# A second pass whose norms, transposes, evacuations and weight gather are placed anew

**Profile.** The page is one execution under the profiler, slowest core; times in us unless marked ns, Lnnn a source line. Parts: engine busy times, 40 slices in busy tenths (PEclk is TensorE's granted clock), DMA queues, the critical chain, the costliest instruction groups (busy, mean ns, idle before and its releaser), DMA issues.

```text
span 1118.7 us, 20062 instructions; the slowest of 8 cores (1114.6 to 1118.7 us)
## 1 busy us (share of the span) xinstructions
PE 1065.9 (95%) x5967; PEld 547.2 (49%) x5967; DVE 737.4 (66%) x1833; ACT 416.2 (37%) x746; POOL 162.6 (15%) x256
## 2 busy tenths in 40 slices
PE   3879998999999999999999999999999999999885
PEld 1335544544454544555444445444554444555653
DVE  3346566667677766666667777666667676766566
ACT  2344433333333333333333333333333323337792
POOL 4011011111111111111111111111111111111000
PEclk9999999999999999999999999999999999999887
DMA  9999434355554443444545444444444554359368
GB/s 180 188 186 167 75 113 78 93 105 104 104 104 89 94 92 74 93 96 88 104 104 105 104 93 92 93 78 89 96 90 100 104 104 104 67 150 320 123 250 317
DMA packets 171769, 134.63 MB, mean 120 GB/s; under 512 B 146064, under 2 KB 146192, under 8 KB 169616
## 3 DMA queue, kind: packets, MB, share of 16 engines
q1 hardware_dynamic: 167904, 112.49, 42.9%
q0 software_dynamic: 3328, 20.71, 10.5%
q10 hardware_dynamic: 432, 0.14, 0.0%
HBM read 83.24 MB, written 31.46 MB: 103 GB/s over the span
## 4 chain that ended last, share of the span: by engine, by line
PE 87%; DMA 7%; DVE 2%; issue 2%; ACT 1%; POOL 1%; DVEq 0%; POOLq 0%; ACTq 0%
PE PA L481 55%; PE PA L501 19%; DMA w_sb<-wqkvg 6%; PE PO L572 2%; PE PO L558 2%; PE PO L561 2%; PE PT L511 2%; PE PS L545 1%; PE PA L756 1%; PE PA L776 1%; PE PS L756 1%; DMA wp_sb<-we_d,mask 1%; PE PO L776 0%; DMA x<-x 0%; POOL grs L390 0%
## 5 line engine op out<-in xcount | busy, mean ns | idle before, releaser
L481 PE MATMUL PA<-w_sb,zT 128*128 128x512 bf16 x2976 | 694.9, 380 | 3.2 <-DVE x L900 1.9
L481 PEld LDWEIGHTS PA<-w_sb,zT 128*128 128x128 bf16 x2976 | 288.3, 98 | 294.8 <-issue 6.0
L501 PE MATMUL PA<-wp_sb,aog 128*128 128x512 bf16 x992 | 219.3, 379 | 0.0
L1227 ACT ACTIVATE v_sb<-PA,dneg 128x256 bf16<-128x256 f32 x124 | 58.9, 475 | 331.3 <-PE PA L481 331.3
L942 DVE TENSOR_TENSOR sT<-PS,mask 128x512 bf16<-128x512 f32 x64 | 44.2, 691 | 170.0 <-PE PS L545 170.0
L501 PEld LDWEIGHTS PA<-wp_sb,aog 128*128 128x128 bf16 x992 | 97.0, 98 | 110.6
L1234 ACT ACTIVATE gate<-PA 128x512 bf16<-128x512 f32 x124 | 74.0, 597 | 141.7 <-PE PA L481 141.7
L870 DVE BATCH_NORM_STATS2 gst<-aog 128x6 f32<-128x256 bf16 x120 | 51.0, 425 | 80.5 <-ACT aog L1245 80.5
L935 DVE SCALAR_TENSOR_TENSOR U<-U,dc,PO 128x256 bf16<-128x256 bf16 x240 | 99.3, 474 | 2.0 <-PE PO L572 1.7
L1245 ACT ACTIVATE aog<-PO 128x512 bf16<-128x512 f32 x120 | 70.9, 592 | 0.8 <-PE PO L561 0.8
L885 DVE TENSOR_SCALAR aog<-aog,gmv,grs 128x256 bf16<-128x256 bf16 x240 | 64.1, 340 | 2.6 <-POOL grs L390 2.6
(11 more groups left out here) (214 smaller groups left out, 960.3 us busy)
## 6 DMA issues: line engine op xcount, KB each, us to landing
x<-x SPq DMA_DIRECT2D x29, 512.0 KB, 4.9
xp<-x SPq DMA_DIRECT2D x28, 512.0 KB, 3.6
w_sb<-wqkvg POOLq DMA_DIRECT2D x12, 1024.0 KB, 41.2
w_sb<-xp SPq DMA_DIRECT2D x24, 512.0 KB, 13.0
out<-w_sb SPq DMA_DIRECT2D x24, 512.0 KB, 3.0
tabq<-tabs SPq DMA_DIRECT2D x29, 256.0 KB, 3.9
tabk<-tabs SPq DMA_DIRECT2D x29, 256.0 KB, 4.0
wp_sb<-wproj POOLq DMA_DIRECT2D x4, 1024.0 KB, 16.9
```

The source lines that it names most:

```text
L481: mm = E.matmul(PA[n % 3][:], zT_of(t)[:, k * 128:(k + 1) * 128], w_sb[:, nb, k, :], start=(k == 0), stop=(k == KF - 1))
L501: mm = E.matmul(PA[n % 3][:], g, wp_sb[:, vt, h * 512:(h + 1) * 512], start=(vt == 0), stop=(vt == 15))
L1227: E.activation(v_of(t)[:, h * 256:(h + 1) * 256], PA[n % 3][:, 0:256], AF.Copy, scale=dneg[:, h:h + 1])
```

**Old kernel.**

| what | value |
|---|---|
| time, median of the runs | 1121.15 us |
| time of the profiled execution | 1120.25 us |
| span of the profiled execution, slowest core | 1118.7 us |
| spans of the eight cores | 1114.6 to 1118.7 us |
| TensorE busy, matmuls | 1065.9 us (95%) |
| VectorE busy | 737.4 us (66%) |
| ScalarE busy | 416.2 us (37%) |
| GpSimd busy | 162.6 us (15%) |
| HBM read, written | 83.24 MB, 31.46 MB |
| last matmul of the first layer's projection ends | 1031.36 us |

**Computes.**

```python
x = x + retention(layernorm(x))             # xpos rotation, 8 heads, decay, group norm, gate, W_proj
v = layernorm(x)                            # input of the feed-forward layer, per batch element
z = layernorm(v) * ln_g + ln_b              # [T, 1024]
z_bn = batchnorm(mean(z, axis=tokens))      # one vector for the whole batch element
probs = softmax(z_bn @ Wr + br)             # 8 experts
e = argmax(probs); gate = probs[e]          # one expert for the whole batch element
h = relu(z @ W_down[e] + b_down[e])         # 1024 -> 64
x = x + (h @ W_up[e] + b_up[e]) * gate      # 64 -> 1024
```

**Modification.**

- Of the 32 norms, tiles 0 to 7 go to ScalarE (as before), 8 to 19 to VectorE, and 20 to 31 to GpSimd, behind the gathers. VectorE does 8 to 12 inside the last iteration of the first pass, 13 to 19 between the steps of the choice; neither ScalarE nor VectorE has norms left in the loop.
- Four more buffers for normed tiles (14 for 10) and two more for transposed ones (18 for 16).
- On TensorE, the transposes of tiles 0 and 1 stand ahead of the column sums, straight behind the last projection; 13 tiles are transposed before the loop (11 before), with fewer `keep_busy` matmuls, and the rest at fixed groups of the loop (`TY_WITH`).
- The fetch of the expert's weights becomes two: W_down with b_down (128 rows of 2,052 bytes), then W_up with b_up (66 rows of 4,096 bytes). What needs only the first no longer waits for the second.
- The copy of W_up to bf16 is made in two halves, behind the first relu; a memset of two rows moves from VectorE to GpSimd.

The host code lays out the two weight arrays to match. The diff, without that and without the lists of names:

```diff
--- before.py
+++ after.py
@@ -66,11 +66,17 @@
 T_ORDER = t_order()
 T_SEQ = {what: n for n, what in enumerate(T_ORDER)}
 
-Z2_DVE = [8, 9, 10, 11, 12, 13, 14, 17, 21, 25, 29]
-Z2_ACT = [t for t in range(NT) if t not in Z2_DVE]
+Z2_DVE = list(range(8, 20))
+Z2_ACT = list(range(8))
+Z2_POOL = list(range(20, NT))
 
 HG = [(0,), (1,)] + [(t, t + 1) for t in range(2, NT, 2)]
 HG_OF = {t: g for g, tiles in enumerate(HG) for t in tiles}
+
+
+N_PRE = 13
+TY_WITH = {0: (14,), 1: (15,), 2: (16, 17), 3: (18,), 4: (19, 20), 5: (21,), 6: (22, 23), 7: (24,),
+           8: (25, 26), 9: (27,), 10: (28, 29), 11: (30,), 12: (31,)}
 
 
 def build_nc():
@@ -83,7 +89,8 @@
     d_ident = nc.dram_tensor("ident_d", [128, 128], BF16, kind="ExternalInput").ap()
     d_tri = nc.dram_tensor("tri_d", [128, 128], BF16, kind="ExternalInput").ap()
     d_cst = nc.dram_tensor("cst_d", [128, C_N], F32, kind="ExternalInput").ap()
-    d_we = nc.dram_tensor("we_d", [8 * 128, 1537], F32, kind="ExternalInput").ap()
+    d_wd = nc.dram_tensor("wd_d", [8 * 128, 513], F32, kind="ExternalInput").ap()
+    d_wu = nc.dram_tensor("wu_d", [8 * 128, 1024], F32, kind="ExternalInput").ap()
     d_xp = nc.dram_tensor("xp", [NT, 128, D], F32, kind="Internal").ap()
     d_out = nc.dram_tensor("out", [NT, 128, D], F32, kind="ExternalOutput").ap()
 
@@ -185,16 +192,17 @@
            + [wp_sb[:, 2 * (t - 24):2 * (t - 24) + 2, :].rearrange("p k n -> p (k n)").bitcast(F32)
               for t in range(24, 28)]
            + [x_sb[t % 4][:] for t in range(28, 32)])
-    z2 = [z_sb[:], qn[:], kn[:], rt1[:], rt2[:], qr[:], ao1[:, 0:1024], ao1[:, 1024:2048], kr[0][:], kr[1][:]]
-    NZ2 = 10
+    z2 = [z_sb[:], qn[:], kn[:], rt1[:], rt2[:], qr[:], ao1[:, 0:1024], ao1[:, 1024:2048], kr[0][:], kr[1][:],
+          kT[:], sT[:], U[:, 0:1024], U[:, 1024:2048]]
+    NZ2 = 14
     zt2 = [r[:, j // 2, (j % 2) * 1024:(j % 2 + 1) * 1024] for r in (v_sb, gate, aog) for j in range(4)]
-    zt2 += [zT[0][:], zT[1][:], U[:, 0:1024], U[:, 1024:2048]]
-    NZT = 16
+    zt2 += [zT[0][:], zT[1][:], tabq[:], tabk[:], tab1[:, 0:1024], tab1[:, 1024:2048]]
+    NZT = 18
     hT = [qT[0:66, j * 256:(j + 1) * 256] for j in range(4)]
     ggT_last = [tabq[:], tabk[:]]
-    we_f = wp_sb[:, 8:12, :].rearrange("p k n -> p (k n)").bitcast(F32)[:, 0:1537]
-    wd_f = we_f[:, 0:512]
-    wu_f = we_f[0:66, 512:1537]
+    we_f = wp_sb[:, 8:12, :].rearrange("p k n -> p (k n)").bitcast(F32)
+    wd_f = we_f[:, 0:513]
+    wu_f = we_f[0:66, 1024:2048]
     wd_bf = wp_sb[:, 12, 0:512]
     wu_bf = wp_sb[:, 13, :]
     bu_h = wp_sb[:, 14, :]
...
@@ -264,6 +272,8 @@
         return 16 * (t - 2)
 
     def z2_done(t):
+        if t in Z2_POOL:
+            return "z2p", Z2_POOL.index(t) + 1
         return ("z2d", Z2_DVE.index(t) + 1) if t in Z2_DVE else ("z2a", Z2_ACT.index(t) + 1)
 
     with contextlib.ExitStack() as stack:
@@ -457,12 +467,29 @@
                     ln1(i + 1)
                 if i <= NT:
                     gn(i - 1)
+                if i == NT + 1:
+                    E.wait_ge(S["o_mm"], 4 * NT)
+                    E.wait_ge(S["a2"], NT - 1)
+                    E.memset(qT[64:66, :], 1.0).then_inc(S["hones"], 1)
+                    E.wait_ge(S["hones"], 1)
                 ln2(i - 2)
 
             E.wait_ge(S["idx"], 1)
-            E.indirect_dma_start(out=we_f, out_offset=None, in_=d_we,
+            E.indirect_dma_start(out=wd_f, out_offset=None, in_=d_wd,
                                  in_offset=bass.IndirectOffsetOnAxis(ap=idx[:, 0:1], axis=0)
-                                 ).then_inc(S["we_in"], 16)
+                                 ).then_inc(S["wd_in"], 16)
+            E.indirect_dma_start(out=wu_f, out_offset=None, in_=d_wu,
+                                 in_offset=bass.IndirectOffsetOnAxis(ap=idx[0:66, 0:1], axis=0)
+                                 ).then_inc(S["wu_in"], 16)
+            for t in Z2_POOL:
+                if t < 28:
+                    E.wait_ge(S[f"xq_in{t}"], 16)
+                E.wait_ge(S["a2"], NT)
+                E.wait_ge(S["ty_mm"], t - NZ2 + 1)
+                if t > Z2_POOL[0]:
+                    E.wait_ge(S["z2p"], t - Z2_POOL[0])
+                E.tensor_scalar(z2[t % NZ2], xs2[t], a_t[:, t:t + 1], na_t[:, t:t + 1],
+                                ALU.mult, ALU.add).then_inc(S["z2p"], 1)
 
 
         @block.tensor
@@ -709,17 +736,18 @@
                 for _ in range(n):
                     E.matmul(PO[0][:], ident[:], wp_sb[:, 15, 0:512], start=True, stop=True)
 
+
+            ty(0)
+            ty(1)
             E.wait_ge(S["ao"], 4 * NT)
-
             E.wait_ge(S["zacc"], NT - 1)
             E.wait_ge(S["ones"], 1)
             E.wait_ge(S["nsum"], 1)
             for k in range(KF):
                 E.matmul(PS[:, k:k + 1], zacc[:, k * 128:(k + 1) * 128], ones[:, 0:1], start=True, stop=True)
             E.matmul(PS[:, 8:9], ones, nsum, start=True, stop=True).then_inc(S["zs0_mm"], 1)
-            for t in range(4):
-                ty(t)
-                keep_busy(3)
+            ty(2)
+            keep_busy(3)
             E.wait_ge(S["zs0"], 1)
             E.wait_ge(S["xadd"], 2 * NT)
             E.wait_ge(S["a2r"], NT)
@@ -728,14 +756,14 @@
                          start=True, stop=True)
             E.wait_ge(S["a2"], NT)
             E.matmul(PS[:, 48:49], ones, na_t[:, NT - 1:NT], start=True, stop=True).then_inc(S["zs_mm"], 1)
+            ty(3)
             ty(4)
             E.wait_ge(S["zb"], 1)
             E.matmul(PS[:, 16:24], ones, lgs, start=True, stop=True).then_inc(S["lg_mm"], 1)
-            for t in range(5, 11):
-                keep_busy(3)
+            for t in range(5, N_PRE):
                 ty(t)
-            keep_busy(3)
-            E.wait_ge(S["we_in"], 16)
+                keep_busy(2)
+            E.wait_ge(S["wd_in"], 16)
             E.wait_ge(S["lg"], 1)
             for k in range(KF):
                 mm = E.matmul(PS[0:64, 32:33], wd_f[:, k * 64:(k + 1) * 64],
@@ -762,7 +790,6 @@
                 if t == HG[g][0]:
                     E.wait_ge(S["relu"], g + 1)
                 if t == 0:
-                    E.wait_ge(S["wu_bf"], 1)
                     E.wait_ge(S["hones"], 1)
                     E.wait_ge(S["ao"], 4 * NT)
                     E.wait_ge(S["st"], 4 * (NT - 1))
@@ -770,6 +797,7 @@
                     m = 2 * t + n
                     if m < 2:
                         E.wait_ge(S["bum"], m + 1)
+                        E.wait_ge(S["wu_bf"], m + 1)
                     if m >= 4:
                         E.wait_ge(S["y_add"], m - 3)
                     j = t - HG[g][0]
@@ -778,13 +806,15 @@
                              ).then_inc(S["y_mm"], 1)
 
             h_mm(0)
+            ty(13)
             for g, tiles in enumerate(HG):
                 if g + 1 < len(HG):
                     h_mm(g + 1)
                 for t in tiles:
                     y_mm(t)
-                    if t + 11 < NT:
-                        ty(t + 11)
+                    if t == tiles[0]:
+                        for u in TY_WITH.get(g, ()):
+                            ty(u)
 
 
         @block.vector
@@ -972,10 +1002,12 @@
                     E.wait_ge(S[f"xq_in{t}"], 16)
                 if t >= NZ2:
                     E.wait_ge(S["ty_mm"], t - NZ2 + 1)
-                elif t == Z2_DVE[0]:
-                    E.wait_ge(S["tq_mm"], PQK + 1)
+                elif t == 8:
                     E.wait_ge(S["tk_mm"], PQK + 1)
                     E.wait_ge(S["kv_mm"], 4 * (NT - 1))
+                elif t == 10:
+                    E.wait_ge(S["o_mm"], 4 * NT)
+                    E.wait_ge(S["st"], 4 * (NT - 1))
                 E.wait_ge(S["a2"], t + 1)
                 E.tensor_scalar(z2[t % NZ2], xs2[t], a_t[:, t:t + 1], na_t[:, t:t + 1],
                                 ALU.mult, ALU.add).then_inc(S["z2d"], 1)
@@ -1014,12 +1046,16 @@
                     ln1_apply(i + 1)
                 if i == NT:
                     logit_weights()
+                    norm2(8)
                     gn_apply(NT - 1, 0)
                     gating(NT - 1, 0)
                     gn_apply(NT - 1, 1)
                     gating(NT - 1, 1)
                 if i >= 4:
                     x_add(i - 2, 0)
+                if i == NT:
+                    norm2(9)
+                    norm2(10)
                 if i == 3:
                     state(2, 0)
                     state(2, 1)
@@ -1035,6 +1071,9 @@
                         state(i - 1, 0)
                         state(i - 1, 1)
                     gating(i - 1, 1)
+                if i == NT:
+                    norm2(11)
+                    norm2(12)
                 if i >= 4:
                     z_sum(i - 2)
                 if i < NT:
@@ -1107,12 +1146,10 @@
             E.wait_ge(S["b2t"], NT)
             E.wait_ge(S["a2"], NT - 1)
             E.bn_aggr(mv2[:], b2t[:].rearrange("p a b -> p (a b)")).then_inc(S["mv2"], 1)
```

(82 more changed lines are left out.)

**Effect.** About level: a run takes 0.27% less time than it did.

| | before | after |
|---|---|---|
| time, median | 1121.09 us | 1118.13 us |
| ratio to before, 95% interval | | 0.9973 [0.9964, 0.9981] |
| time of the profiled execution | 1120.25 us | 1120.45 us |
| span of the profiled execution, slowest core | 1118.7 us | 1118.9 us |
| spans, median of the eight cores | 1116.75 us | 1114.45 us |

The change is worth 3.0 us, a quarter of the 12.6 us that were forecast. In some executions four of the eight cores run at a lower granted clock and take longer; the ratios leave these out, and one kernel of the experiments, which has two executions left, has no interval.

A forecast was written before the change was run, and what follows sets the result against it. Bound: choice of the expert, then a loop set by DMA stores. First store at 1052 us plus 47, 3 and 4 us gives a span of 1106, with 2 above it 1108 us; predicted 1108.5 us, range 1103 to 1118.

The forecast's parts named there:

- strongest way to a slower kernel: GpSimd norms: if a wide one took 6 us, twelve from 1043 us hold tile 31 until 1115 us; kernel about 1130 us.
- I count 4 us gained on the first W_up matmul: Choice of the expert: all gains there together bring the first W_up matmul 4 us earlier, from 1053.72 to about 1049.5 us.
- The forecast's sum: Whole end: first W_up matmul 1049.5, first store 1052, stores 47, slow start 3, last landing 4; span 1106 us.
- three parts behind the 4 us: Choice: second column sums about 2 us earlier; first gather 4 us instead of 5.95; ScalarE's 13 evacuations then nearly bind.
- The third part: Choice, after the shortened gather: ScalarE's 13 evacuations nearly bind, so only 4 us in all are counted.
- The loop: Add-and-store loop: turns from ScalarE's into the DMA's, about 50 us for some 60; ScalarE 1.3 us a tile, adds 44 us.
- The stores: Loop's end: 32 stores of 512 KB need 47 us at 354 GB/s, from a first store at 1052 us.
- the forecast's 47, 3 and 4 us: First store to end: 47 us of stores, 3 lost to a slow start, 4 to the last landing.
- the 3 us allowed for a slow start: Start of the loop's stores: 3 us lost, added to the 47 us of stores.

**Why the prediction was wrong.**

**The main cause: GpSimd's norms stretch the last step of the choice.** The forecast had the twelve norms start beside the rest of the choice and asked only whether GpSimd would be done in time. It was, at 1.20 us a norm, where the forecast's strongest way to a slower kernel had supposed 6. But they run beside VectorE's two instructions for each half of the expert's bias rows, for which the forecast had no term. Those grew from 0.53 and 0.74 us to 1.31 and 1.52 us, because each waits until a GpSimd norm has ended: on one core they end 0.28 or 0.53 us behind the end of a norm, all four times. The four took 5.8 us instead of 2.9 before, and the first add started 24.75 us behind the last projection instead of 22.97. TensorE, which stood waiting, went on at a granted clock of 0.66 on one core. With one wait that lets GpSimd start its norms only behind the bias rows, the four took 2.7 us and the kernel 1113.17 us, 0.9930 of before instead of 0.9973: 4.8 us, more than the whole 3.0 us that the change gained.

The Trainium skill, "SBUF — State Buffer", section "Who interferes with whom", says that GpSimd shares a port pair with VectorE's second pair, that a VectorE instruction with two SBUF inputs, or one in a 2-port mode, contends with GpSimd for it, and that whoever issues first holds the pair for the whole instruction while the other waits; the trace agrees, in the bias rows and in the scaling of W_down (0.68 us without GpSimd's norms, 1.52 us with them). By the same section a VectorE instruction with at most one SBUF input, outside those modes, does not contend with GpSimd; the trace agrees, since the adds, with one input in PSUM, took 0.69 us with and without a GpSimd norm beside them.

**"I count 4 us gained on the first W_up matmul": the step that failed.** The forecast's sum put the first W_up product at 1049.5 us and the first store at 1052 us, 18.1 and 20.6 us behind the last projection. Measured, as medians of the cores, were 22.0 and 26.5 us. So the first product came 0.3 us earlier than before, and not 4. The second product, which waits for the second half of the bias rows, came 2.4 us later than before. The end of the span was 7.9 us later than forecast (82.5 us behind the projection, where the sum gives 74.6), and 5.9 us of that stood already at the first store.

Two of the three parts behind the 4 us were right. The column sums came 1.6 us earlier (2 forecast), and the first gather landed 3.3 to 3.6 us after its issue (4 forecast, 4.9 to 6.4 before). The third part said that ScalarE's 13 evacuations "nearly bind"; in fact they and the transposes that feed them held TensorE longer than the gather did. On one core of the changed kernel, the gather (issues view, us to landing last; then the timeline), the thirteenth transpose and the first matmul that needs W_down:

```profile
wp_sb<-wd_d,mask POOLq DMA_INDIRECT x1, 3.3
```

```profile
1042.88 1.11 POOL L478 DMA_INDIRECT wp_sb<-wd_d,mask  x1 [5.66 <-DVE mask L1174]
...
1048.03 0.61 PE L538 MATMUL PT<-ident,U 128*128 128x128 bf16 x8
...
1048.99 1.09 PE L769 MATMUL PS<-cst,wp_sb 128*64 128x1 f32 x16
```

W_down was there at 1046.2 us, worked out as 1042.88 plus 3.3, and was first used 2.8 us later, behind the thirteenth transpose and two idle matmuls. So the gather had stopped being the limit, and the rest of its gain went into waiting. With GpSimd's norms held back and four idle matmuls more, the first product came at 19.5 us, the first store at 22.2 and the end at 76.6 us behind the projection: of the 2.0 us still missing at the end against the forecast, 1.4 stand at the first product. That the transposes' place ahead of the first use of W_down costs them is argued from these rows; no run moved it.

**The loop: right in kind.** ScalarE's share fell from 23.79 to 15.27 us of 24, and from the first to the last add it took 45.8 us (44 forecast for the adds, 54.4 before). About half of that comes from work that now stands ahead of the loop: with the norms of tiles 20 to 31 on ScalarE, spread over the loop, it was 49.5 us.

**The stores: right rate and nearly the right length, begun too late.** They moved 339 to 362 GB/s from 1070 us on (354 forecast). The Trainium skill, "HBM Reference", section "Specifications (TRN2)", gives some 358 GB/s for each core; the trace agrees. From the first store to the end it took 55.3 us, where the forecast's 47, 3 and 4 us add up to 54 (61.2 before); with GpSimd's norms held back and four idle matmuls more it took 54.2. So the 3 us allowed for a slow start were short by little, though on one core the DMA moved only 61 GB/s from 1054 to 1060 us and 116 from 1060 to 1066. From 1070 us on the DMA sets the end: 6.5 us gained at the last add were worth 3.3 at the end of the span. With half of each tile stored, the changed kernel takes 0.9891 and the kernel before 0.9939 of the time, a difference of 5.4 us instead of 3.0. So what the adds gain behind a late start of the stores is partly lost again.

**A second loss: the clock.** With transposes and idle matmuls taken out ahead of the second column sums, TensorE stands still 0.6 to 0.8 us for the last tile's norm factors. On one core, the slowest, the sums then took 3.55 us at half the clock (0.50) instead of 1.92, and the index came 2.0 us later than on the others. On the other cores the clock fell behind the sums and slowed the transposes (on one core the eight matmuls of one took 1.01 us instead of 0.61): with the index at 10.0 us the bias rows began 18.8 us behind the projection at the earliest. With four idle matmuls more, the index came at 9.8 to 10.0 us on all cores, the bias rows began at 17.9 us at the earliest, and the time was 0.9954 of before. With both losses mended the kernel takes 1110.49 us, 0.9918 of before: 9.2 of the 12.6 us that were forecast, by a change that differs from the one forecast in one wait and four matmuls. The forecast's range ended at 1118.0 us; it priced the work moved, and not what the moved work does to its neighbours.

**What stays open.** Why the clock falls sooner on one core than on others behind the same wait, no run here shows. Nor is that wait alone shown to be what lets it fall: in the kernel before, which does not wait there, it fell on seven of eight cores too, but behind the sums.

**What to carry to other kernels.**

Work that is moved to an idle engine is to be priced by what runs beside it in the new place, and not only by its own length: look in the timeline for the chain that it will overlap, and keep it off that chain with one wait if there is slack later. When a stage ends on full DMA, the adds or products that feed it are worth only as much as they let the transfers start earlier. A transfer that is shortened gains nothing once the engine that uses it is held by its own order.

**What the runs showed of the hardware.**

- A VectorE instruction over two partitions, 0.53 us with GpSimd's norms held back, took 1.18 to 1.42 us beside norms of 128x1024 on GpSimd. Wide ones are stretched too: a VectorE norm beside a GpSimd norm of 1.20 us took 2.27 us instead of 0.81. It goes the other way as well: the next GpSimd norm, beside a VectorE norm of 0.80 us, took 2.00 us instead of 1.20.
- Small GpSimd instructions are stretched in the same way. With VectorE's norms beside them, the two that make the last tile's norm factor took 0.67 and 1.03 us instead of 0.19 and 0.55; these 0.96 us are more than the 0.80 us that TensorE then waited for them ahead of the column sums.
- Between 1036 and 1044 us the granted clock fell to its lower level (1.2 of 2.4 GHz) on all eight cores of the changed kernel, behind a stand of TensorE of 0.6 to 0.8 us, but on only one core soon enough to slow the column sums much: there 16 small matmuls took 3.55 us, on the others 1.92. With four idle matmuls in that stand it still fell on three of eight cores, none of them soon enough for the sums (1.84 us). In the kernel before it fell between 1038 and 1044 us on seven of eight cores, and the sums took 1.84 us on all.
